# First half of self-attention's q and k made beside the last cross-attention unit

### What is the reference?

```python
# x (16, 64, 256), ctx (16, 1601, 256)
x = x + cross_attention(layernorm(x), ctx)        # 16 heads of 64
x = x + self_attention(layernorm(x))              # 16 heads of 16, 64 tokens a batch, qkv and out bias
x = x + ffn(layernorm(x))
# self_attention: softmax(q k^T / 4 - |i - j| * 0.5**head) v, then out_w, out_b
# ffn: softmax gate, top 2 of 8 experts, silu(x w1) * (x w3) w2; plus the shared experts
```

### What was edited?

Self-attention's weights, biases and distance bias are loaded into parts of cross attention's tiles (`sT`, `wq`, `wkT`) that are no longer used. The normalisation of token tiles 0 to 3 goes into unit `NU - 1`, their transposes and three of four q and k products into unit `NU`, the fourth into `NU + 1`. The means and roots of tiles 0 to 6 move to unit `NU - 2`. In self-attention the order becomes values, scores, then the second half's transposes, values, q and k; softmax runs three pairs ahead. The output bias is added to `x1` in place, on GpSimd between the shifts. For q and k of the second half all eight masked copies remain, split between ScalarE and VectorE; for the first half ScalarE makes all eight.

```diff
+        front = Front(xn=wq[:, 0, :]..., xnT=wq[:, 1, :]..., wqk=wkT[:, 0:4, :]..., wvs=wkT[:, 4:6, :],
+            woT=wkT[:, 6:8, :], qT=sT[:, 0:2, :], kd=sT[:, 2:10, :]..., alibi=sT[:, 10:12, :]..., ...)
 # cross attention
+        def ps_front(n):
+            return ps_s[:, (1, 0, 2, 1)[n], :]
 # SyncE, behind the context loop
+            sp.dma_start(front.bqk[:], bqk_d).then_inc(front_in, 16)
+            sp.dma_start(front.diag[:], diag_d).then_inc(front_in, 16)
+            sp.wait_ge(qk_ps, 2 * NB)
+            sp.dma_start(front.wqk, ...)    # and front.wvs, front.woT
+            sp.wait_ge(sub_done, NC * (NU - 1) + 12)
+            for e in range(2):
+                sp.dma_start(front.alibi[T * e:T * e + T, :], alibi_d).then_inc(alibi_in, 16)
 # ScalarE
+            def take_front_q(o):
+                act.wait_ge(fqk_ps, o + 1)
+                act.activation(front.qT[:, o, :], ps_front(o), ACT.Identity, bias=front.bqk[:, o:o + 1]
+                               ).then_inc(fq_ready, 1)
+            def take_front_k(o, heads):
+                act.wait_ge(fkbias_ready, 1)
+                act.wait_ge(fqk_ps, 3 + o)
+                for j in heads:
+                    act.activation(front.kd[:, o, j, :], ps_front(2 + o), ACT.Identity, bias=front.kbias[:, o, j:j + 1],
+                                   scale=front.diag[:, j:j + 1]).then_inc(fk_ready, 1)
-                if u0 == NU + 1 and c == 1:
+                if u0 == NU - 2 and c == 10:
                     roots(2, slice(0, NT - 1))
+                if u0 == NU and c == 3:
+                    act.wait_ge(fxnT_ps, 1)
+                    for t in range(KT):
+                        act.activation(front.xnT[:, t, :], ps_s[:, 2 * t, :], ACT.Copy).then_inc(fxnT_ready, 1)
+                if u0 == NU and c in (6, 8):
+                    take_front_q(c // 2 - 3)
+                if u0 == NU and c in (10, 11):
+                    take_front_k(0, range(2 * c - 20, 2 * c - 18))
+                if u0 == NU + 1 and c == 10:
+                    take_front_k(1, range(4))
 # VectorE
-                if u0 == NU + 1 and c == 1:
+                if u0 == NU - 2 and c == 9:    # means; inverse_roots at c == 12
...
+                if u0 == NU - 1 and c in (4, 6, 8, 10):
+                    dve.wait_ge(q_ps, NB)
+                    k = c // 2 - 2
+                    dve.tensor_scalar(front.xn[:, k, :], x1[:, k, :], mv[:, k, 0:1], lnt[:, 2, k:k + 1], ALU.subtract,
+                                      ALU.mult).then_inc(fxn_ready, 1)
 # TensorE
+            def make_front(n):
+                if n == 0:
+                    pe.wait_ge(front_in, 80)
+                    pe.wait_ge(fxnT_ready, KT)
+                if n == 3:
+                    pe.wait_ge(fq_ready, 1)
+                for t in range(KT):
+                    last = pe.matmul(ps_front(n), front.wqk[:, t, P * n:P * n + P], front.xnT[:, t, :], start=t == 0,
+                                     stop=t == KT - 1)
+                last.then_inc(fqk_ps, 1)
+                if u0 == NU and c == 2:
+                    pe.wait_ge(s_ready, NC * NU)
+                    for t in range(KT):
+                        for k in range(NT // 2):
+                            pe.wait_ge(fxn_ready, k + 1)
+                            last = pe.transpose(ps_s[:, 2 * t, P * k:P * k + P], front.xn[:, k, P * t:P * t + P], ident[:])
+                    last.then_inc(fxnT_ps, 1)
                 if weighed(u0) and c >= LAG:
                     weigh(u0 - 1, c - LAG)
+                if u0 == NU and c in (5, 7, 9):
+                    make_front(c // 2 - 2)
+                if u0 == NU + 1 and c == 9:
+                    make_front(3)
 # self-attention: TensorE
-            transpose_xn(0, 0, ps_a[:, 0:2])
-            pe.wait_ge(wqk_in, 48)
...
-            for n in range(4):
-                make_qk(n)
-            transpose_xn(0, 1, ps_c)
-            pe.wait_ge(wv_in, 64)
             make_v(0)
             make_v(1)
             scores(0)
             scores(1)
+            transpose_xn(0, 1, ps_c)
...
             make_v(2)
             make_v(3)
-            for n in range(4, 8):
+            scores(2)
+            for n in range(4):
...
                 make_qk(n)
-            scores(2)
 # self-attention: GpSimd
-            for n in range(NT):
-                pool.tensor_tensor(x1b[:, n, :], x1[:, n, :], bout[:], ALU.add).then_inc(x1b_ready, 1)
-            expert_weights(0, 0)
-            shift(0)
-            shift(1)
+            shift(0)
+            add_bout(range(2))
+            shift(1)
+            normalise(0)
+            add_bout(range(2, 4))
+            shift(2)
+            normalise(1)
             expert_weights(0, 0)
+            add_bout(range(4, NT))
             for i in range(NT):
-                normalise(i)
                 if i + 2 < NT:
-                    shift(i + 2)
+                    normalise(i + 2)
+                if i + 3 < NT:
+                    shift(i + 3)
```

More of the change, by code:

```diff
@@ L1 @@
+from collections import namedtuple
 from contextlib import ExitStack
@@ L40, with cross_attention @@
 BIG = 1e30
-def cross_attention(nc, x, ctxT, ctx, Wq, WkT, Wv, Wo, ident_d, ident, x1, stats, mv, lnt):
+Front = namedtuple("Front", "xn xnT wqk wvs woT qT kd alibi bqk diag kbias")
+def cross_attention(nc, x, ctxT, ctx, Wq, WkT, Wv, Wo, ident_d, ident, x1, stats, mv, lnt, sT, wq, wkT, front,
+                    WqkT, WV, WoT, bqk_d, diag_d, alibi_d):
     with ExitStack() as stack:
@@ L130, in cross_attention @@
         x1_stats_ready = sem("x1_stats_ready")
+        front_in = sem("front_in")
+        alibi_in = sem("alibi_in")
+        fxn_ready = sem("fxn_ready")
+        fxnT_ps = sem("fxnT_ps")
+        fxnT_ready = sem("fxnT_ready")
+        fkbias_ready = sem("fkbias_ready")
+        fqk_ps = sem("fqk_ps")
+        fq_ready = sem("fq_ready")
+        fk_ready = sem("fk_ready")
         def wait(eng, s, count):
@@ L245, in _ @@
                     load_ctx(b + 1, g)
+            sp.dma_start(front.bqk[:], bqk_d).then_inc(front_in, 16)
+            sp.dma_start(front.diag[:], diag_d).then_inc(front_in, 16)
+            sp.wait_ge(qk_ps, 2 * NB)
+            sp.dma_start(front.wqk, WqkT.rearrange("(t p) n -> p t n", p=P)).then_inc(front_in, 16)
+            sp.dma_start(front.wvs, WV.rearrange("(t p) n -> p t n", p=P)).then_inc(front_in, 16)
+            sp.dma_start(front.woT, WoT.rearrange("(t p) n -> p t n", p=P)).then_inc(front_in, 16)
+            sp.wait_ge(sub_done, NC * (NU - 1) + 12)
+            for e in range(2):
+                sp.dma_start(front.alibi[T * e:T * e + T, :], alibi_d).then_inc(alibi_in, 16)
+            sp.wait_ge(front_in, 80)
+            sp.wait_ge(alibi_in, 32)
         @block.gpsimd
@@ L509, in slot @@
                     take_q(i + (u0 + 2) // 4)
+                if u0 == NU - 2 and c == 9:
+                    dve.wait_ge(x1_stats_ready, NT - 1)
+                    means(range(NT - 1))
+                if u0 == NU - 2 and c == 12:
+                    inverse_roots(2, range(NT - 1))
+                if u0 == NU - 1 and c in (4, 6, 8, 10):
[3 more added lines that the diff above has]
+                                      ALU.mult).then_inc(fxn_ready, 1)
+                if u0 == NU - 1 and c == 12:
+                    dve.wait_ge(front_in, 80)
+                    dve.tensor_tensor(front.kbias[:], front.bqk[:, 2:4].unsqueeze(2).to_broadcast([P, KT, 4]),
+                                      front.diag[:].unsqueeze(1).to_broadcast([P, KT, 4]), ALU.mult
+                                      ).then_inc(fkbias_ready, 1)
                 if u0 == 0 and c == 1:
@@ L653, in _, with self_attention_and_experts @@
             over_slots(pe, slot)
-def self_attention_and_experts(nc, x1, stats, mv, lnt, alibi_d, WqkT, bqk, WV, bV, WoT, bo, gateT, gate_bias,
-                               experts, ident, rank_d, diag_d, out):
+def self_attention_and_experts(nc, x1, stats, mv, lnt, front, bV, bo, gateT, gate_bias, experts, ident, rank_d, out):
     with ExitStack() as stack:
@@ L780, in ps_qk @@
         def ps_qk(n):
-            return ps_a[:, n, :] if n < 4 else ps_c[:, n % 2, :]
-        def kd_copy(o, j, h):
-            return kd[:, o, j, 512 * h:512 * h + 512]
+            return ps_c[:, n % 2, :]
         @block.sync
         def _(sp):
-            sp.dma_start(wqk[:], WqkT.rearrange("(t p) n -> p t n", p=P)).then_inc(wqk_in, 16)
-            sp.dma_start(bqk_s[:], bqk).then_inc(wqk_in, 16)
-            sp.dma_start(diag[:], diag_d).then_inc(wqk_in, 16)
+            sp.dma_start(bv[:], bV).then_inc(wv_in, 16)
             sp.dma_start(bout[:], bo.partition_broadcast(P)).then_inc(bout_in, 16)
[L793 to L797, removed]
             sp.dma_start(gw[:], gateT.rearrange("(t p) n -> p t n", p=P)).then_inc(wrest_in, 16)
@@ L818, in _, with add_bout @@
             pool.memset(gates[:, :, NE:NX], 1.0).then_inc(ones_set, 1)
```

(137 more changed lines are left out.)

43 lines of the change are left out of this document (6 added, 37 removed).

### What did one profiled run look like?

How to read it: one execution, slowest core, us unless ns; L and a number is a source line. 1 busy time by engine, 2 the same in 40 slices (tenths; PEclk the granted TensorE clock), 3 DMA queues, 4 the chain that set the end, 5 groups by cost and what they waited for, 6 DMA issues and landing times. The chain is left out here.

```text
span 1631.6 us, 27418 instructions
## 1 busy us (share of the span) xinstructions
PE 1590.4 (97%) x8976; PEld 1272.8 (78%) x8976; DVE 1196.4 (73%) x1734; ACT 991.7 (61%) x1675; POOL 938.8 (58%) x606
## 2 busy tenths in 40 slices
PE   8999999999999999999999999999999997889999
PEld 6687788778777887777877887788778774568888
DVE  4877776777677777787777777777787886775555
ACT  4666666666566666665666666766666663553332
POOL 2756665766565766666656666665666655541120
PEclk9999999999999999999999999999999999999999
DMA  6111110202010101111111111111111002001110
GB/s 212 61 40 43 40 43 12 71 12 70 12 57 26 46 33 43 33 49 35 49 33 45 37 40 43 40 43 39 43 40 42 20 1 76 27 1 59 39 39 26
DMA packets 59609, 70.13 MB, mean 43 GB/s; under 512 B 3776, under 2 KB 58320, under 8 KB 59472
## 3 DMA queue, kind: packets, MB, share of 16 engines
q1 hardware_dynamic: 59472, 68.42, 13.4%
HBM read 67.36 MB, written 1.05 MB: 42 GB/s over the span
## 5 line engine op out<-in xcount | busy, mean ns | idle before, releaser
L281 POOL TENSOR_TENSOR pT_lo<-pex,pT_hi 128x512 fp32r<-128x512 f32 (+1 forms) x416 | 592.1, 1435 | 258.6 <-ACT pT_hi L350 257.3
L344 ACT ACTIVATE sT<-ps_s 128x512 f32<-128x512 f32 (+1 forms) x416 | 248.1, 596 | 443.0 <-DVE smax L485 342.1
L448 DVE TENSOR_TENSOR acc<-acc,pex 128x512 f32<-128x512 f32 (+1 forms) x352 | 372.5, 1058 | 0.2
L485 DVE TENSOR_TENSOR smax<-ps_s,smax 128x512 f32<-128x512 f32 (+1 forms) x352 | 241.7, 687 | 155.9 <-PE ps_s L568 149.5
L568 PE MATMUL ps_s<-qk_hi,ctxT_hi 128*128 128x512 f32 (+1 forms) x832 | 336.8, 405 | 3.7 <-issue 2.7
L582 PE MATMUL ps_o<-pT_hi,ctx_hi 128*128 128x512 f32 (+1 forms) x832 | 333.0, 400 | 5.6 <-POOL pT_lo L281 5.3
L582 PE MATMUL ps_o<-pT_lo,ctx_hi 128*128 128x512 f32 (+1 forms) x832 | 329.6, 396 | 0.0
L568 PE MATMUL ps_s<-qk_lo,ctxT_hi 128*128 128x512 f32 (+1 forms) x832 | 328.9, 395 | 0.0
L568 PE MATMUL ps_s<-qk_hi,ctxT_lo 128*128 128x512 f32 (+1 forms) x832 | 328.4, 395 | 0.0
L582 PE MATMUL ps_o<-pT_hi,ctx_lo 128*128 128x512 f32 (+1 forms) x832 | 326.8, 393 | 0.0
L474 DVE TENSOR_TENSOR pex<-sT,ps_m 128x512 f32<-128x512 f32 (+1 forms) x416 | 280.1, 674 | 9.8 <-PE ps_m L602 5.8
(11 more groups left out here) (168 smaller groups left out, 1790.7 us busy)
## 6 DMA issues: line engine op xcount, KB each, us to landing
ctx_raw<-in_ctx_dram SPq DMA_DIRECT2D x64, 384.0 KB, 3.7
ctxT_raw<-in_ctxT_dram SPq DMA_DIRECT2D x48, 384.0 KB, 4.1
w_raw<-in_experts_dram SPq DMA_DIRECT2D x10, 768.0 KB, 4.7
ctxT_raw<-in_ctxT_dram SPq DMA_DIRECT2D x16, 449.0 KB, 3.5
ctx_raw<-in_ctx_dram SPq DMA_DIRECT2D x16, 65.0 KB
wq<-in_Wq_dram SPq DMA_DIRECT2D x2, 512.0 KB, 6.2
wkT<-in_WkT_dram SPq DMA_DIRECT2D x2, 512.0 KB, 7.1
wv<-in_Wv_dram SPq DMA_DIRECT2D x1, 1024.0 KB, 7.3
```

What stands on the lines that cost most here:

```text
L281: pool.tensor_tensor(pT_lo[0:w, m0 % NH_, :], pex[0:w, m0 % NP_, :], pT_hi[0:w, m0 % NH_, :].bitcast(F32), ALU.subtract).then_inc(lo_done, 1)
L344: act.activation(sT[0:w, c, :], ps_s[0:w, BANK[c], :], ACT.Copy).then_inc(s_ready, 1)
L448: dve.tensor_tensor(acc[0:wk, :], q, p, ALU.add).then_inc(acc_done, 1)
L485: dve.tensor_tensor(smax[0:w, :], ps_s[0:w, BANK[c], :], before, ALU.max).then_inc(max_done, 1)
```

### What were the times without the change?

| what | value |
|---|---|
| median of 3 runs | 1635.17 us (1631.04 to 1638.08) |
| the profiled execution | 1633.48 us, span 1631.6 us |
| mean granted TensorE clock | 0.994 |
| PE busy | 1590.4 us (97%) |
| DVE busy | 1196.4 us (73%) |
| ACT busy | 991.7 us (61%) |
| POOL busy | 938.8 us (58%) |

### What was expected?

VectorE was taken to bound the last attention unit, and one chain through DMA, q and k, values, softmax and pair loop the stretch behind it. 1635.2 - 21 + 8 gave 1622 us, 8 times in 10 between 1613 and 1630.

### Faster or slower?

The kernel now needs 0.7% more time.

| | before | after |
|---|---|---|
| median (5 runs each) | 1634.53 us (1631.04 to 1638.08) | 1644.91 us (1643.68 to 1646.28) |
| the profiled execution, its span | 1633.48 us, 1631.6 us | 1644.48 us, 1642.7 us |
| mean granted TensorE clock | 0.994 | 0.988 |

The ratio is 1.007 with a 95% interval of 1.0057 to 1.0084: the changed kernel is slower, by about 10 us. The busy times hardly moved (PE 1591.1, DVE 1193.7, ACT 995.4, POOL 938.9 us): the same work is done, with more waiting. Part 2 of the page after shows where: in slices 35 and 36 the digits are 6 and 7 for PE (8 and 8 before), 4 and 6 for DVE (7 and 7), 3 and 4 for ACT (5 and 5), and the clock digit falls from 9 to 7.

The account below looks back on a forecast made before the run.

Parts of the forecast that it names:

- Softmax one pair further ahead: In self-attention's pair loop: deeper softmax removes 2 us of waits; the loop otherwise stays at TensorE's chain, about 4.5 us a pair.
- The loop starts 19 us earlier: Behind the boundary: first probabilities were transposed 40.6 us behind it; some 21 us of TensorE work remain, so 19 us saved.
- TensorE's own work ahead of the loop: Boundary to loop: value blocks 3.7 us each, score sets 1 each, transposes 0.9, other half's q and k 8; some 21 us.
- Given back ahead of the boundary: Last cross-attention units up to the boundary: work moved there, with its normalisation and square roots, costs together 8 us.
- Normalisation and square roots: In the units ahead of the last one: square roots and normalisation, with two table loads, cost 1 us.
- The transposes and three products: Beside the last attention unit: about 6.5 us of work where TensorE has under 3 us free; 3 to 4 us longer.
- The last product and the four copies behind the projection: Between output projection and boundary: last q and k product and four ScalarE copies of 0.70 us cost 3 to 4 us.
- The strongest way to the other side: Last unit's exponentials delayed 10 us by in-order queues, GpSimd starting the loop 35 us behind the boundary: 1638 us; slower, 0.04.

### Why was the prediction wrong?

Forecast were 1622 us and a gain; measured were 1644.91 us and a loss of 10. The main cause is the deeper softmax. With it alone, on the kernel before, the time is 1644.16 us; with the other part alone, the early q and k, it is 1632.88 us, as the kernel before within the measurement. The rest of the miss is that the early q and k brought far less than forecast. Times below are those of the profiled executions; "the boundary" is where self-attention's code begins (1373.83 us before, 1375.97 us after).

- **Softmax one pair further ahead should take 2 us of waits out of the loop, which otherwise stays at about 4.5 us a pair.** This step failed. VectorE makes the scores and maxima of a pair, GpSimd shifts, ScalarE takes the exponentials, and VectorE sums them. The change moved the scores one iteration ahead, but the sums two. Before, a pair's sums came two iterations behind its scores, with another pair's scores between, so two pairs overlapped. After, they come one iteration behind with nothing of another pair's softmax between, and VectorE waits in each iteration for the exponentials of the pair whose maxima it has just found (3.10 us each time in the even cycle). One pair at a time goes through shift 1.91, exponentials 1.06, sums 1.23, reciprocal and residual 0.93, scores 1.22 and maxima 1.23 us, with the gaps between them 7.73 us for each pair against 4.53. From pair 1 to pair 5 the copies of transposed probabilities took 32.4 us (1413.83 to 1446.24) where they had taken 19.6 (1415.51 to 1435.13): 12.8 us lost. Nor were there 2 us of waits to take out: before, VectorE was busy for 16.01 of the 16.38 us from 1421.51 to 1437.89, with pairs 2 to 5 in the loop.
- The mechanism was undone in two steps. With scores and shift ahead of sums and normalising the changed kernel took 1637.63 us. What was left there came from another queue: ScalarE's copy for pair i+1 stood behind the exponentials of pair i+3, whose scores TensorE makes only in that iteration (before, VectorE read them an iteration later). With the exponentials moved behind that copy as well it took 1631.09 us, at 4.5 to 5.3 us a pair. The Trainium skill, "PSUM — Partial Sum Buffer", section "Engine vs sequencer instructions", calls the queues of ScalarE, VectorE and GpSimd strict FIFO. By that rule the trace agrees: copies that TensorE had ready at 1409 us started at 1413.83, behind exponentials that waited for GpSimd.
- **The loop starts 19 us earlier.** TensorE's own work ahead of the loop came out close: its transposes of pair 0 start 21.6 us behind the boundary where 21 had been forecast, though the terms written down for it add up to about 19 only and took three score sets at 1 us each where the cited row has 1.92. The base was wrong. The transposes at 1414.36 us in the chain before are those of pair 1; pair 0's start at 1405.96 us, 32.1 us behind the boundary and not 40.6. So the term was 10.5 us. Most of it went on the way to pair 1, which was copied 37.9 us behind the boundary against 41.7, a gain of 3.8 us: GpSimd waits 3.35 us for the first weight split on ScalarE, splits for 3.43 us and adds the bias for 2.76 us, and only then normalises pair 2 and shifts pair 3, whose exponentials stand ahead of pair 1's copy. That GpSimd's work held pair 1 was shown with the softmax undone: with this work moved into the loop, pair 1 was copied 6.5 us earlier. The time did not fall, though (1633.87 us against 1632.88): more than half of the 6.5 us was given back in the loop, where the same work now stood.
- **Given back ahead of the boundary: 8 us.** Mis-sized: the two traces show 3.5 us. Normalisation and square roots, forecast at 1 us, cost 1.4 us (the last full unit took 38.9 us from one reduction of the maxima to the next, where it had taken 37.5) and 0.05 us. The transposes and three products, forecast at 3 to 4 us, cost 0.1 us: from that reduction to the output projection it was 33.78 us instead of 33.67. TensorE had been free for 5.3 us of that stretch, not only for the 2.70 us of the window read, and VectorE, busy for 31.16 of 33.67 us, set its length. The last product and the four copies behind the projection cost 3.7 us, as forecast (projection to boundary 4.87 us instead of 1.21). Against that the projection itself took 3.72 us instead of 5.41. This 1.7 us is no effect of the change: with only the softmax deepened, on the kernel before and with its code ahead of the boundary unchanged, it was 3.72 us too. Without it the change gave back 5.2 us.
- **The strongest way to the other side** named 10 us of delay for the last unit's exponentials, and GpSimd's queue, with 1638 us. Nothing like 10 us is in the unit: the whole stretch up to the boundary is 3.5 us longer. GpSimd's queue explains a few us at most: with the weight split and the last bias adds out of its head, in the changed kernel, the serial loop began 6.7 us earlier, but the time was 1641.77 us, 3.1 us less.
- **TensorE's lower clock** is a consequence and not the cause. The granted clock is 0.79 from 1411 to 1444 us, an average over its two levels of 1.2 and 2.4 GHz, behind waits of up to 4.2 us of TensorE. The deeper softmax alone has the same 7.73 us a pair at 0.86, and the early q and k alone 4.53 us at 0.86. In the serial cycle TensorE isn't on the chain, and behind it, from pair 5's copy to the experts' first matmul, both kernels take 15.6 us. The clock does seem to cost time in the overlapped order with ScalarE's queue as it was: project, transposes and scores stand in the chain there with 2.07, 1.71 and 1.81 us, where the faster variant has 1.13, 0.87 and 1.07. The Trainium skill, "TensorE: Matmul & The Clock Gate", section "What's actually happening", says that a block watches how busy TensorE has been and gates its clock by that; the traces agree in the rough: TensorE was busy for 18.88 of those 33 us in the changed kernel, at 0.79, and for 22.78 us in the variant with both moves, at 0.90, but for 21.30 us with the first move alone, at 0.76, as its work itself takes longer at the lower level.

The sum, in the two traces: from the boundary to the experts' first matmul 85.8 us instead of 76.9 (8.9 more; 3.8 us gained at pair 1, 12.8 lost by pair 5), and 3.5 us ahead of the boundary. That is 12.4; the profiled run after reached the last units 1.4 us earlier, which leaves the 11.1 us between the spans. In medians, the measured time is 22.9 us above the forecast: 13.8 us go away with the loop in the right order, and the other 9 are in the main the early q and k, which were to gain 11 us net of the work ahead of the boundary and gained 1.6 by themselves.

### What carries over to other kernels?

"One stage further ahead" has to be checked queue by queue: count the iterations between a stage's producer and its consumer on each engine, and for each in-order queue ask what the instruction behind a wait could have done. Here the sums moved two iterations ahead and the scores they depend on one, so the distance between them shrank from two iterations to one, and with it went the slack that made the pairs overlap. Before a saving is read off a chain of waits, make sure which iteration a row belongs to, since a chain shows only the iteration that came last.

### What did the runs show of the hardware?

- A VectorE `tensor_tensor` on 128x4 elements with two SBUF inputs took 3.35 us beside a GpSimd `tensor_tensor` of 3.43 us that had started 0.09 us ahead of it (2.90 beside one of 3.44 in another variant), and 0.16 to 0.17 us alone. Both times the two ended within 0.01 us of each other, at 1445.12 and 1445.11 and at 1437.02 and 1437.01 us. The Trainium skill, "SBUF — State Buffer", section "SBUF: two separate sides", describes a port pair that VectorE and GpSimd share as an exclusive lock, held for a whole instruction, where a VectorE operation with two SBUF inputs is one that needs it. The trace agrees. So moving work to an idle stretch of GpSimd isn't free if VectorE has a chain of small operations there.
- The output projection of the last unit, 16 matmuls, took 5.41 us in the trace before, at a granted clock of 0.50 from 1368 to 1370 us, and 3.72 us in the seven other traces. The products that the change added ahead of it are not the reason: the kernel with the deeper softmax alone doesn't have them and took 3.72 us, and in the 33.67 us ahead of the projection TensorE was busy for 28.36 us there and for 28.34 us in the kernel before. So one group of matmuls can differ by 1.7 us between executions with equal work ahead, and a difference of this size between two single traces has to be looked for in a third before it is put down to a change. The rows before and with the deeper softmax alone:

```profile
1367.21 5.41 PE L631 MATMUL ps_y<-wo,attT 128*128 128x256 f32 x16 [0.96 <-DVE attT L498]
```

```profile
1366.50 3.72 PE L631 MATMUL ps_y<-wo,attT 128*128 128x256 f32 x16 [0.96 <-DVE attT L498]
```
